# A graph network kernel: the second head's sum moved a turn later, the first sum's listed steps taken from two buffers, messages handed over in two parts

### What does this kernel compute?

```python
    x = x + segment_sum(h[src], dst)                                   # first sum
    msg = einsum("nd,rdo->nro", h, weight)[src, rel_type] * norm       # 16 relations
    x = x + relu(segment_sum(msg, dst))                                # messages
    x = x + three_steps_of_elastic_propagation(h, src, dst)            # dense adjacency
    for l in range(5):                                                 # attention, 2 heads
        x_j = (h @ W)[src] + edge_attr @ eW.T + eb                     # (edges, 2, 64)
        alpha = leaky_relu((concat([x_i, x_j], -1) * att).sum(-1), 0.2)
        ex = exp(alpha - segment_max(alpha, dst)[dst])
        out = segment_sum(x_j * ex / segment_sum(ex, dst)[dst], dst).mean(heads) + b
        h = relu(out) if l < 4 else out
    x = x + h
```

### What was edited?

In the first sum the listed steps take turns on two buffers of `est`, `rows`, `at` and `hot`; a step's load is issued two turns ahead, the gathers of a step wait only until the step two before it was reduced (`pass0.hot` with a credit of 2), and its product on PE, one group of its own in bank 7, comes within the next block's turn. The sum is added to `x` at the end of that turn. In the messages stage `rel_msg` is written and summed in two parts of 7 and 6 tiles, each with its own hand-over. In attention the second head's sum of step n and the addition of its listed sum (`settled`) move to step n+1, between `first_product` and `weigh`; `attributes_cells` moves behind `weigh`; and on PE the fetches of the block after next come ahead of the listed step's products. Left out below are the merges of two semaphores into others and the credits that go with the new counts.

```diff
--- before.py
+++ after.py
...
         rel_at = [sb(f"rel_at{k}", [P, CH], I32) for k in range(PER_TURN)]
         rel_hot = [a.rearrange("p (t e) -> p t e", e=P) for a in (edge_y[:, 0:CH * P], flat[:, 0:CH * P])]
         rel_msg = sb("rel_msg", [P, CH, FEAT])
+        MSG_PARTS = ((0, CH // 2 + 1), (CH // 2 + 1, CH))
         rel_norm = sb("rel_norm", [P, CH])
         RELSUM = NCOL + RELS * FEAT
         rel_sum = room[:, RELSUM:RELSUM + NBK * FEAT]
...
                 self.hot = sem(f"{name}_hot")
                 self.summed = sem(f"{name}_summed")
 
-        pass0, pass3 = Pass("sum", 1), Pass("gat", 2)
+        pass0, pass3 = Pass("sum", 2), Pass("gat", 2)
         g_T = sem("g_T")
         g_tgt = sem("g_tgt")
         g_Tc = sem("g_Tc")
...
                              sortedA[bass.ds(step * (SLOTS * P), SLOTS * P), :].rearrange(
                                  "(q p j) w -> p q (j w)", p=P, j=K)).then_inc(landed, 16)
 
-            sp.wait_ge(s_z0, 1)
+            sp.wait_ge(s_t0, 2)
             load_cells(0, 0)
+
+            def load_est(n, p):
+
+                sp.wait_ge(s_estP, n + 1)
+                sp.wait_ge(s_estD, n + 1)
+                load_step(n, p, s_est[p])
+
+            for p in range(2):
+                load_est(p, p)
 
             def picks_out(b, p, last=False):
                 if not last:
...
                     sp.sem_inc(aside, 1)
                     sp.wait_ge(s_pick, b * UNITS + UNITS)
                     load_cells(b + 1, 1 - p)
-                first = of_block(sp, first_i, b, 0)
-                end = of_block(sp, end_i, b, 1)
-                with sp.Fori(first, end) as step:
-                    sp.wait_ge(s_estP, step + 1)
-                    sp.wait_ge(s_estD, step + 1)
-                    load_step(step, 0, s_est)
                 sp.wait_ge(s_kept, b * UNITS + (UNITS + 3))
                 sp.dma_start(picks[bass.ds(b * P, P), :], pick_d[p][:]).then_inc(s_pickst[p], 16)
                 sp.wait_ge(s_packed, b + 2)
                 sp.dma_start(parts[bass.ds(b * P, P), :], part_st[p]).then_inc(s_attrst[p], 16)
                 sp.dma_start(attrs[bass.ds(b * P, P), :], attrE[p][:, 0:TPB, :].rearrange("p t f -> p (t f)")
                              ).then_inc(s_attrst[p], 16)
+                if not last:
+                    load_est(b + 2, p)
 
             with sp.Fori(0, (NB - 1) // 2) as i:
                 for p in range(2):
                     picks_out(i * 2 + p, p)
             picks_out(NB - 1, 0, last=True)
+            pairs0 = pairs_of(sp)
+            with sp.Fori(0, pairs0 - NB // 2) as i:
+                for p in range(2):
+                    load_est(i * 2 + (NB + 1 + p), p)
+            for p in range(2):
+                sp.wait_ge(s_est[p], pairs0 * 16 + 16)
+                sp.sem_inc(aside, 1)
 
 
             sp.wait_ge(s_packed, NB + 1)
...
                     bass.IndirectOffsetOnAxis(ap=index[:, t:t + 1], axis=0)).then_inc(landed, 16)
 
 
-            pool.wait_ge(s_z0, 1)
+            pool.wait_ge(s_t0, 2)
             nc.gpsimd.iota(node_no, [[1, NBK * P]], base=0, channel_multiplier=0).then_inc(s_node_no, 1)
             pairsA = pairs_of(pool)
-            steps0 = of_block(pool, end_i, NB - 1, 1)
             pool.wait_ge(s_tab0, 16)
-            with pool.Fori(0, steps0) as step:
-                pool.wait_ge(s_est, step * 16 + 16)
-                pool.wait_ge(pass0.summed, step + 1)
-                pool.sem_inc(aside, 1)
-                nc.gpsimd.tensor_copy(at[0][:], est[0][:, :, C_SRC]).then_inc(pass0.idx, 1)
-                pool.wait_ge(pass0.idx, step + 1)
-                pool.sem_inc(s_estP, 1)
-                for t in range(SLOTS):
-                    gather(table0, rows[0], FEAT, at[0], t, pass0.landed[0])
+            with pool.Fori(0, pairsA) as i:
+                for p in range(2):
+                    n = i * 2 + p
+                    pool.wait_ge(s_est[p], i * 16 + 16)
+
+                    pool.wait_ge(pass0.hot, n + 1)
+                    pool.sem_inc(aside, 1)
+                    nc.gpsimd.tensor_copy(at[p][:], est[p][:, :, C_SRC]).then_inc(pass0.idx, 1)
+                    pool.wait_ge(pass0.idx, n + 1)
+                    pool.sem_inc(s_estP, 1)
+                    for t in range(SLOTS):
+                        gather(table0, rows[p], FEAT, at[p], t, pass0.landed[p])
 
 
             pool.wait_ge(s_hblk, NBK)
...
             pairsA, turns = pairs_of(pe), parts_of(pe)
 
 
-            def turned(b, p):
+            def listed_sum(n, p):
+                pe.wait_ge(pass0.hot, n + 3)
+                for q in range(Q):
+                    mm = nc.tensor.matmul(bank[7][:, 0:FEAT], hot[p][:, q, :], rsum[:, q, :],
+                                          start=(q == 0), stop=(q == Q - 1))
+                mm.then_inc(pass0.summed, 1)
+
+            def turned(b, p, first=False):
                 for u in range(UNITS + 2):
+                    if u == 6 and not first:
+                        listed_sum(b - 1, 1 - p)
                     if u < UNITS:
                         pe.wait_ge(s_pick, b * UNITS + (u + 1 + UNITS))
                         pe.wait_ge(s_kept, b * UNITS + (u + 1))
...
                                                   zp[:, t // RANKS * GROUP + half, 0:3 * FEAT],
                                                   start=(n == 0), stop=(n == NH - 1))
                 mm.then_inc(s_sumE, 1)
-                nc.tensor.matmul(bank[7][:, 0:FEAT], identb[:], zerosb[:, 0:FEAT], start=True, stop=False,
-                                 skip_group_check=True)
-                first = of_block(pe, first_i, b, 0)
-                end = of_block(pe, end_i, b, 1)
-                with pe.Fori(first, end) as step:
-                    pe.wait_ge(pass0.hot, step + 1)
-                    for q in range(Q):
-                        mm = nc.tensor.matmul(bank[7][:, 0:FEAT], hot[0][:, q, :], rsum[:, q, :],
-                                              start=False, stop=False, skip_group_check=True)
-                    mm.then_inc(pass0.summed, 1)
-
-            pe.wait_ge(s_z0, 1)
-            whole(pe, turned)
+
+            pe.wait_ge(s_t0, 2)
+            turned(0, 0, first=True)
+            whole(pe, turned, first=1)
+            with pe.Fori(0, pairsA - NB // 2) as i:
+                for p in range(2):
+                    listed_sum(i * 2 + (NB - 1 + p), p)
 
             pe.wait_ge(s_w1, 80)
             with pe.Fori(0, NBK // 2) as i:
...
 
                 lo, hi, off = windows_of(pe, chunk)
                 with pe.Fori(lo, hi) as b:
-                    pe.wait_ge(m_msg, b + off + 1)
                     pe.wait_ge(m_kept, b + off)
                     nc.tensor.matmul(bank[7][:, 0:FEAT], ident[:], rel_sum[:, bass.ds(b * FEAT, FEAT)],
                                      start=True, stop=False, skip_group_check=True)
-                    for t in range(CH):
-                        mm = nc.tensor.matmul(bank[7][:, 0:FEAT], rel_hot[k % 2][:, t, :], rel_msg[:, t, :],
-                                              start=False, stop=(t == CH - 1), skip_group_check=True)
-                    mm.then_inc(m_sum, 1)
+                    for part, (t0, t1) in enumerate(MSG_PARTS):
+                        pe.wait_ge(m_msg, (b + off) * 2 + (part + 1))
+                        for t in range(t0, t1):
+                            mm = nc.tensor.matmul(bank[7][:, 0:FEAT], rel_hot[k % 2][:, t, :], rel_msg[:, t, :],
+                                                  start=False, stop=(t == CH - 1), skip_group_check=True)
+                        mm.then_inc(m_sum, 1)
 
             by_turns(pe, dense_block, sums)
 
...
                     if rest:
                         fetched(i * 2 + (p + 1), 1 - p, range(FETCH, EUNITS))
                     of_rows(ahead)
+                    if fetch:
+                        fetched(i * 2 + (p + 2), p, range(0, FETCH))
                     pe.wait_ge(g_val, n + 2)
                     pe.wait_ge(g_valA, n + 2)
                     for q in range(Q):
...
                                                   val[:, q * K + j, :, :].rearrange("p h c -> p (h c)"),
                                                   start=(q + j == 0), stop=(q == Q - 1 and j == K - 1))
                     mm.then_inc(pass3.summed, 1)
-                    if fetch:
-                        fetched(i * 2 + (p + 2), p, range(0, FETCH))
                     across(ahead)
 
                 fetched(0, 0, range(EUNITS))
...
 
             for credit, amount in ((s_pick, UNITS), (s_turned, UNITS), (s_packed, 1), (s_kept, 3), (s_sumE, 2), (s_pickst[0], 16),
                                    (s_pickst[1], 16), (s_attrst[0], 32), (s_attrst[1], 32), (e_partfree, 2), (s_sumfree, 1),
-                                   (s_estP, 1), (s_estD, 1), (m_used, PER_TURN), (m_msg, BASE), (m_sum, BASE), (m_kept, BASE), (s_dinit[1], 1), (s_ranked, 2),
```

(114 more changed lines are left out.)

### Where does the old version spend its time?

How to read it: one execution, slowest core, us unless ns; L and a number is a source line. 1 busy time by engine, 2 the same in 40 slices (tenths; PEclk the granted TensorE clock), 3 DMA queues, 4 the chain that set the end, 5 groups by cost and what they waited for, 6 DMA issues and landing times.

```text
span 7525.5 us, 170276 instructions
## 1 busy us (share of the span) xinstructions
PE 4718.4 (63%) x54765; PEld 4191.3 (56%) x54844; DVE 4438.6 (59%) x11145; ACT 2623.1 (35%) x9051; POOL 3451.5 (46%) x3472
## 2 busy tenths in 40 slices
PE   4555554456567777877554666666566656656666
PEld 3444444455525665656454665566566656656665
DVE  4555554444424444444316887688678868876886
ACT  1111111144420000000002665466356636663664
POOL 4777776744407766665002443344244424442442
PEclk6555556677757666666787776777677767776776
DMA  5111111155523222221344333333333333333333
GB/s 200 23 23 23 23 23 22 28 112 112 117 101 89 79 68 77 66 80 55 127 165 110 87 86 63 72 87 87 47 87 87 81 57 85 86 62 79 87 87 38
DMA packets 524391, 581.03 MB, mean 77 GB/s; under 512 B 333405, under 2 KB 404754, under 8 KB 501810
## 3 DMA queue, kind: packets, MB, share of 16 engines
q1 hardware_dynamic: 416434, 483.69, 21.4%
q0 software_dynamic: 107776, 95.21, 10.0%
HBM read 427.12 MB, written 151.50 MB: 77 GB/s over the span
## 4 chain that ended last, share of the span: by engine, by line
PE 29%; ACT 20%; DVE 16%; issue 10%; POOL 10%; DMA 7%; DVEq 5%; SPq 2%; ACTq 0%; POOLq 0%
ACT room L1344 14%; PE bank L1058 6%; POOL cells L761 6%; DVE acc L2059 5%; PE bank L1141 5%; PE bank L1039 4%; ACT rel_more L1361 4%; POOL rows L781 2%; DMA room<-dense 2%; DMA rows<-table,at 2%; PE bank L1069 1%; PE bank L1199 1%; PE bank L1011 1%; POOL sortedA L761 1%; DVE rel_msg L1913 1%
## 5 line engine op out<-in xcount | busy, mean ns | idle before, releaser
L781 POOL DMA_INDIRECT rows<-table,at x1600 | 1559.5, 975 | 2712.1 <-ACT at L1318 1375.0
L1141 PE MATMUL bank<-zp,pick 128*128 128x66 bf16 x27375 | 1062.1, 205 | 233.3 <-ACT room L1333 151.3
L1141 PEld LDWEIGHTS bank<-zp,pick 128*128 128x128 fp8e4 x27375 | 1044.0, 106 | 285.1 <-issue 277.2
L1344 ACT ACTIVATE room<-room,exE 128x64 f32<-128x64 f32 x4750 | 1154.8, 395 | 17.3 <-DVEq L2060 17.3
L761 POOL DMA_INDIRECT cells<-chunkA,chunk_at x806 | 842.1, 1045 | 393.1 <-issue 293.4
L1163 PE MATMUL bank<-rel_more,hot 128*128 128x162 f32 x2600 | 650.9, 437 | 261.8 <-ACT rel_more L1361 247.5
L1163 PEld LDWEIGHTS bank<-rel_more,hot 128*128 128x128 f32 x2600 | 616.7, 300 | 269.5 <-issue 250.9
L2059 DVE TENSOR_REDUCE acc<-room 128x3078 f32 (+1 forms) x125 | 419.8, 3358 | 126.5 <-ACT room L1344 125.4
L2030 DVE TENSOR_TENSOR room<-room 128x1539 f32<-128x1539 f32 x625 | 470.2, 752 | 39.4
L1115 PE MATMUL bank<-newmax,edge_y 128*128 128x2 f32 x540 | 121.0, 328 | 530.6 <-DVEq L2120 530.6
L1115 PEld LDWEIGHTS bank<-newmax,edge_y 128*128 128x128 f32 x540 | 109.5, 284 | 562.7 <-DVEq L2120 562.7
(11 more groups left out here) (374 smaller groups left out, 9096.7 us busy)
## 6 DMA issues: line engine op xcount, KB each, us to landing
pick<-picks SPq DMA_DIRECT2D x150, 1168.0 KB, 6.4
room<-dense SPq DMA_DIRECT2D x75, 800.0 KB, 4.3
attrE<-attrs SPq DMA_DIRECT2D x125, 314.5 KB, 2.8
picks<-pick SPq DMA_DIRECT2D x25, 1168.0 KB, 4.7
rows<-table,at POOLq DMA_INDIRECT x1600
est<-sortedA SPq DMA_DIRECT2D x165, 150.0 KB, 2.6
dense<-room SPq DMA_DIRECT2D x25, 832.0 KB, 3.6
dense<-room SPq DMA_DIRECT2D x25, 768.0 KB, 3.7
```

The costliest lines, as they stand in the source:

```text
L781: nc.gpsimd.indirect_dma_start(buffer[:, t, 0:width], None, table, bass.IndirectOffsetOnAxis(ap=index[:, t:t + 1], axis=0)).then_inc(lande ...
L1141: mm = nc.tensor.matmul(unit_at[p][u][:, k * GW:(k + 1) * GW], pick[p][:, n, :], zp[:, t // RANKS * GROUP + half, part * GW:(part + 1) * G ...
L1344: ins = nc.scalar.activation(inner[:, 0:FEAT, t], rowsE[p][:, t, 0:FEAT], ACT.Copy, scale=exE[p][:, t * HEADS + 1:t * HEADS + 2])
```

### How long did it take before?

| what | value |
|---|---|
| time, median of 3 | 7518.73 us (7516.91 to 7524.33) |
| profiled execution, its time / span | 7527.22 / 7525.5 us |
| PE / PEld / DVE / ACT / POOL busy | 63% / 56% / 59% / 35% / 46% |
| stretch of the first sum, 1516 to 2128 us (25 turns) | 612 us: PE busy 349.69, DVE 258.64, ACT 272.72, POOL 239.69; clock 0.71, DMA share 0.51 |
| messages with the dense matrices, 2270 to 3610 us | 1340 us: PE busy 1038.19, DVE 643.19, ACT 100.28, POOL 859.07; clock 0.69 |
| DVE's `rel_msg` products in the stretch (L1913) | 86, of 1024 ns |
| one fetch of 168 products on PE (L1141, at 5632.26 us) | 5.46 us |
| attention, first layer's steady steps: DVE idle before the row maximum (L2114, at 5616.64 us) | 0.16 us, on issue |

### What was predicted before the run?

The prediction took each of three stages to be limited by a chain across engines, not by one full engine. First sum 185, messages 60 and attention 55 made 300 us gained, so 7220 us, range 7140 to 7310.

### Did it help?

The edit saved 2.8% of the run time.

The kernel takes 7308.09 us (median of 4, 7303.2 to 7311.38) against 7517.82 before (median of 4, one more than in the table ahead): a ratio of 0.9719, 95% interval 0.9702 to 0.9736. The change makes it faster by 210 us. The profiled execution spans 7305.5 us, 220.0 less than before.

What follows compares the result with a forecast made beforehand.

Steps and rivals of the forecast that it cites:

- one of the three terms: Attention, 125 block steps: net 0.45 us a step gained, about 55 us.
- the two other terms: The first sum, about 185 us gained, and the messages stage, about 60 us gained.
- the first sum: First stage, 25 turns: gathers run beside the cells' work, 24.5 us a turn becomes 17, about 185 us gained (150 to 235).
- PE's filling and transfers on one ring: First sum: pipeline filling, the list product on PE and transfers queued on one ring, within an estimated 17 us a turn.
- Messages: Messages stage: with halves PE waits just for ACT's copy, 0.7 us less in most of 86 windows, about 60 us.
- Attention: Attention: 1.0 us wait for ACT goes, transposes' wait comes out (0.78 against 0.16 us); net 0.45 us a step, about 55 us.
- the term that the forecast put at nothing: Attention: the rest of a 23.86 us step is DVE's own work and issue gaps, which bound the step from then on.
- The fetches ahead of the products: Attention, PE: moving fetches before the list products keeps their 5.46 us of work out of the way of the row maximum's wait.
- The strongest way to lose: List products finish after DVE's scores, some 3 us in each of 125 steps; first sum stays transfer-held; about 7745 us; slower 0.04.

### Why was the prediction right or wrong?

The time came out 210 us lower, where 300 had been forecast as the likeliest. 7308.09 us lies in the range of 7140 to 7310 us, at its very end. The direction was right, but one of the three terms had the wrong sign. That the time still falls into the range is luck in part: the two other terms came out 43 us larger than forecast, the largest of them for another reason than the one given.

**The main cause is the first sum.** There each block's turn ended with a listed step: load the list, gather 10 times 128 rows, reduce, multiply. The forecast was 185 us, from turns of 24.5 us that would become 17. The traces show 24.0 and 15.2 us, and the next stage starts 205.9 us earlier. From the first to the last reduce of gathered rows the stage took 379.3 us after, 576.7 before. The kernel before with this part alone took 7329.74 us, a ratio of 0.9746, against 0.9719 for the whole change: it carries nearly all of the net gain.

**What in it gains was put down in the wrong place.** The forecast said that the gathers had waited for the previous turn's listed product, as one buffer makes them. GpSimd's waits in the kernel before show that this was the smaller part: 179.5 us in 16 turns for the list to arrive, and 66.2 us in 8 turns for the product. With two buffers and free gathers but each list loaded in its own turn, the kernel took 7487.37 us, 179 more than the changed one. With the lists early but the gathers held until the step before was reduced, it took 7382.2 us, 74 more. Loading the list two turns ahead is thus the condition of the gain; the freedom of the gathers adds its share on top. The two amounts together are more than the 206 us: each part needs the other. The limit of a turn that was forecast, PE's filling and transfers on one ring, wasn't it either: GpSimd's ten gathers and their indices take 13.8 us of the 15.2.

**Messages: right in mechanism, sized low.** Writing and summing a window's messages in two halves was to save 0.7 us a window, 60 us. PE's gap between windows fell from 1.25 to 0.50 us, and the stage shortened by 81.7 us; in the kernel with the first sum's part alone it kept its length (1321.3 us, 1323.2 before). PE's waits at a window's start explain 68.5 of the 81.7 us: 261.0 us before; 68.9 and 123.6 us, in two places, after. The 123.6 us are 25 waits ahead of the first products behind the dense work; by the order of the program PE waits there for half of DVE's multiplication and no longer for all of it. What the other 13 us are was not looked for.

**Attention is the step that failed.** The forecast took 1.0 us a step off DVE's wait for ACT, put 0.62 us back for PE's transposes (0.78 less 0.16), and made it 55 us gained. Its own two amounts give 0.38 us a step over 125 steps, 48 us and not 55. The amounts themselves were right: the wait for ACT fell by 121.9 us in all, the wait before the row maximum rose by 75.6. What failed is the term that the forecast put at nothing without a reason: it took the rest of a step to be DVE's own work and gaps, and those to stay as they were. The moved addition needs the number of its block, which DVE reads from memory into a register. In the old order that read ran beside the first head's long product and cost nothing; in the new one it stands behind the second head's reduce and a drain, with nothing left to run beside it. DVE's idle time ahead of the addition rose from 63.1 to 161.5 us. Reading that number earlier, and nothing else, gave 7235.65 us, 72 less. The early read saved 85.5 us of issue time over 120 additions, 0.7 us each, of which the load instruction itself (TENSOR_LOAD in DVE's queue) takes 305 ns in the median and the operations on registers around it the rest. The Trainium skill gives `tensor_load` a floor of about 600 ns (DMA: Bandwidth & Descriptors, Latency and other measured facts); the trace's load, 305 ns, is shorter than that, and only the whole read comes near it. Also, moved behind the attention weights, the product of the cells' attributes has 32.6 us of gaps ahead of it that it didn't have. It stands behind a drain there too, and DVE's queue has an operation on registers of 120 to 132 ns (L2075) ahead of it; no run moved it alone, so that this is the cause is likely and not shown. With attention put back the kernel took 7248.7 us: this part costs 59 us, where 55 of gain were forecast. The kernel with the early read is 13 us under that, so without the exposed read the part would have gained a little, and the read is the larger share of the error, not all of it. The error of some 115 us is more than the whole miss of 90; the first two stages gave 43 us more than forecast, and the propagation in between took 7.4 us more, which is within its spread.

**The fetches ahead of the products did not help.** The forecast said that they kept 5.46 us of PE work out of the row maximum's way. With the second head's sum gone from the end of the step, DVE's scores come late enough, in the step looked at, for PE to do both in either order. With the fetches put back behind, the time was 7290.56 us, ratio 0.9689 (0.9669 to 0.9709), and attention 23 us shorter in the trace: the new order won nothing and may have cost that. Together with the early read the old order was not run. In one step of the new order PE stands idle for 6.2 us ahead of the transposes, its granted clock there is 0.50 (1.2 GHz), and DVE waits 0.78 us; in one of the old order PE ended the fetches 1.35 us before the transposes, the clock is 1.00 (2.4 GHz), and DVE waits 0.53 us. Over attention DVE waits 101.4 us in the new order ahead of the row maximum, and 80.3 in the old one. The Trainium skill says in TensorE: Matmul & The Clock Gate, What's actually happening, that the throttled clock is the default and activity releases it; the two traces agree. The strongest way to lose that the prediction named, products that end after DVE's scores, did not happen.

### What carries over to other kernels?

Before crediting a second buffer with a gain, read who held its first instruction: here the index list's load, on another queue, had kept the gathers waiting longer than the buffer did, and a second buffer without the early load would have given little. When work is moved to a new place in an engine's program, list what it needs besides its data: a register read that used to hide beside a long instruction comes out in full where the instruction in front of it is drained. And a wait that is off the path keeps others off it too: a row maximum that was free while a 3.36 us reduce stood before it cost 0.6 us a step once the reduce had gone.

### What did the runs show of the hardware that was not expected?

PE's idle time sets the price of the small products behind it, also when the same work is only put in another order. The list's 20 products in a step took 5.52 us before, behind 2.04 us of idle time (granted clock 0.53 over them), and 3.00 us after (1.00), where the fetches run directly ahead of them. A step's products before and after:

```profile
5603.02 5.52 PE L1163 MATMUL bank<-rel_more,hot 128*128 128x162 f32 x20 [2.04 <-ACT rel_more L1361]
...
5322.97 3.00 PE L1182 MATMUL bank<-rel_more,hot 128*128 128x162 f32 x20
```

The transposes behind them went the other way: one took 437 ns in the mean after the change (granted clock 0.50 in the step looked at), and 315 ns with the fetches put back behind the products. For the step, which waits for the transposes and not for the products, the trade was no gain: attention was 23 us longer.

A read of one number by DVE from memory into a register shows as idle time on "issue" ahead of DVE's next instruction, and not as busy time: 0.7 us each, of which the load takes 0.3. Issued while a 2.69 us product runs, it adds no idle time: with two reads there instead of one, DVE's idle time ahead of the next operation (`tgt_q`) stayed at 7.5 us.
